# Turn, value and output products one step closer to the scores, the reciprocal ahead of the maxima

## What was changed

In both attentions TensorE turns unit u - 1 instead of u - 2 in step u, multiplies unit u - 2 by the values instead of u - 3, and unit u - 3 by the output weights instead of u - 4. ScalarE's copies and its high part, and VectorE's low part and the addition of a finished batch, move by one unit as well. On VectorE the reciprocal of unit u - 1 now stands ahead of the maxima of unit u. GpSimd's program, the buffers and every operation stay as they are; the loops are one step shorter.

```diff
@@ block.tensor
-            for u in range(G + 4):
+            for u in range(G + 3):
                 b, at = divmod(u, U)
                 if u < G:
                     scores(u)
...
+                if 1 <= u < G + 1:
+                    turn(u - 1)
                 if 2 <= u < G + 2:
-                    turn(u - 2)
-                if 3 <= u < G + 3:
-                    values(u - 3)
-                if u >= 4:
-                    output(u - 4)
+                    values(u - 2)
+                if u >= 3:
+                    output(u - 3)
@@ block.scalar
-            for u in range(G + 3):
+            for u in range(G + 2):
...
-                if 2 <= u < G + 2:
-                    turned(u - 2)
-                if u >= 3:
-                    high_output(u - 3)
+                if 1 <= u < G + 1:
+                    turned(u - 1)
+                if u >= 2:
+                    high_output(u - 2)
@@ block.vector
-            for u in range(G + 4):
+            for u in range(G + 3):
                 b, at = divmod(u, U)
-                if u >= 4:
-                    low_output(u - 4)
-                if b >= 1 and at == 4:
+                if u >= 3:
+                    low_output(u - 3)
+                if b >= 1 and at == 3:
                     add_output(b - 1)
+                if 1 <= u < G + 1:
+                    invert(u - 1)
                 if u < G:
                     maxima(u)
-                if 1 <= u < G + 1:
-                    invert(u - 1)
                 if u + 2 < G:
                     take("Q", u + 2)
```

## The program it belongs to

```python
x = x + _L0_xattn_ref(ctx_512, _layernorm(x), Wq, Wk, gamma_raw)   # top-k mask of similarities
x = x + _L0_ffn_ref(_layernorm(x), ...)    # attention 0: 16 heads of 128, 4 key heads, rope; then 8 experts
x = x + _L1_xattn_ref(_layernorm(x), ctx_512, ctx_512)
x = x + _L1_ffn_ref(_layernorm(x), ...)    # attention 1: 32 heads of 64, 8 key heads; then 8 experts

def attention(x, wq, wk, wv, wo):          # x: rmsnorm of the input
    q, k, v = x @ wq, x @ wk, x @ wv       # by heads; rope on q and k in attention 0
    scores = einsum('bhqd,bhkd->bhqk', q, k) / sqrt(HD)
    probs = softmax(where(causal, scores, min))
    return einsum('bhqk,bhkd->bqhd', probs, v).reshape(b, s, H * HD) @ wo
```

## The kernel as it stood

| | before |
|---|---|
| median of 3 runs | 1432.87 us |
| the profiled execution's own time | 1431.86 us |
| its span | 1430.1 us |
| TensorE matmuls busy (share of the span) | 1096.7 us (77%) |
| VectorE busy | 764.5 us (53%) |
| ScalarE busy | 590.8 us (41%) |
| GpSimd busy | 399.8 us (28%) |
| L778, the division, 192 times | 154.6 us busy, 225.6 us idle before it, ended by the reciprocal L870 |
| L695, the exponents, 384 times | 170.1 us busy, 137.1 us idle before it, ended by the maxima L862 |
| L874, the low part of the output, 96 times | 49.3 us busy, 126.4 us idle before it, 125.7 of them ended by L709 |

### Profiler output for the unedited kernel

One profiled execution on the slowest core, in us unless ns is written; L12 is line 12 of the kernel. 1 busy time (PEld: TensorE's weight loads), 2 busy tenths in 40 slices (PEclk: granted clock), 3 DMA queues, 4 the chain that ended last, 5 costly groups with the idle time before them and its releaser, 6 DMA issues. The chain is left out here.

```text
span 1430.1 us, 23638 instructions
## 1 busy us (share of the span) xinstructions
PE 1096.7 (77%) x6420; PEld 762.0 (53%) x6421; DVE 764.5 (53%) x2643; ACT 590.8 (41%) x1653; POOL 399.8 (28%) x559
## 2 busy tenths in 40 slices
PE   2015999998329997079985999999992499999991
PEld 1004898887325554024424777777762365566650
DVE  5995776764733333578854556565543233333333
ACT  4002555554412221068874667676660122222220
POOL 1502655542340000533216434343333200000004
PEclk9999999999559999559996999999995699999996
DMA  9000000000762002251100000000005702240014
GB/s 355 16 0 1 1 1 1 1 2 1 326 235 111 0 0 90 79 192 52 52 11 1 2 1 2 1 2 1 2 1 217 278 1 87 89 175 1 0 44 129
DMA packets 32467, 91.62 MB, mean 64 GB/s; under 512 B 2432, under 2 KB 26304, under 8 KB 29696
## 3 DMA queue, kind: packets, MB, share of 16 engines
q1 hardware_dynamic: 29312, 82.21, 15.2%
q0 software_dynamic: 3072, 8.39, 1.9%
HBM read 67.00 MB, written 19.40 MB: 60 GB/s over the span
## 5 line engine op out<-in xcount | busy, mean ns | idle before, releaser
L1213 PE MATMUL bank<-ring,e_xf 128*128 x552 | 265.2, 604 | 12.4 <-DVE e_xf L1298 10.9
L695 ACT ACTIVATE a_p<-a_p,a_nmax 128x128 f32<-128x128 f32 (+1 forms) x384 | 170.1, 445 | 137.1 <-DVE a_nmax L862 137.1
L778 POOL TENSOR_TENSOR a_p<-a_p,a_rinv 128x256 f32<-128x256 f32 x192 | 154.6, 826 | 225.6 <-DVE a_rinv L870 225.6
L1264 ACT ACTIVATE e_up<-bank 128x256 f32<-128x256 f32 x138 | 52.9, 383 | 309.0 <-PE bank L1213 309.0
L1304 DVE TENSOR_TENSOR e_hid<-e_up,bank 128x256 f32<-128x256 f32 x138 | 58.1, 421 | 193.0 <-ACT e_up L1264 193.0
L1213 PEld LDWEIGHTS bank<-ring,e_xf 128*128 128x128 f32 x552 | 104.9, 194 | 92.6 <-issue 84.9
L1344 POOL DMA_INDIRECT c_rows<-ys,slot x32 | 30.7, 958 | 416.1 <-PEq L1339 406.9
L862 DVE CUSTOM_DVE_ANT_0 a_p<-bank,con 128x128 f32<-128x128 f32 (+1 forms) x384 | 116.3, 353 | 52.1 <-issue 51.7
L1231 PE MATMUL bank<-ring,e_hidT 128*128 x552 | 142.3, 380 | 2.0 <-ACT e_hidT L1270 2.0
L546 PE MATMUL bank<-a_yb,whi 128*128 128x256 f32 x640 | 135.7, 308 | 9.3 <-POOL wlo L454 6.8
L546 PEld LDWEIGHTS bank<-a_yb,whi 128*128 128x128 f32 x640 | 103.6, 195 | 33.6 <-issue 28.0
(11 more groups left out here) (187 smaller groups left out, 1968.5 us busy)
## 6 DMA issues: line engine op xcount, KB each, us to landing
ring<-wm SPq DMA_DIRECT2D x6, 6144.0 KB, 18.1
wraw<-wa SPq DMA_DIRECT2D x10, 1024.0 KB, 12.4
xs<-zero SPq DMA_DIRECT2D x2, 2944.0 KB, 28.0
k_rep<-ctx_rep SPq DMA_DIRECT2D x4, 1024.0 KB, 7.8
x_xslot<-x_xq SPq DMA_DIRECT2D x16, 256.0 KB, 2.6
ys<-e_acc SPq DMA_DIRECT2D x2, 1536.0 KB, 5.9
e_acc<-xs SPq DMA_DIRECT2D x2, 1408.0 KB, 10.0
keys<-k_part SPq DMA_DIRECT2D x4, 512.0 KB, 2.6
```

The lines of the kernel that those rows point to most:

```text
L695: nc.scalar.activation(p, p, ACT.Exp, scale=-1.0, bias=nmax[u % 3][:, k:k + 1], accum_out=total[u % 3][:, k:k + 1]).then_inc(expd, 1)
L778: nc.gpsimd.tensor_tensor(p, p, r[:, :, k:k + 1].to_broadcast([P, 2, n]), ALU.mult).then_inc(p_ok, 1)
L1213: mm = nc.tensor.matmul(psH[par][:], xf[par][:, k, :], ring[:, bass.ds(w + k * 2 * CF, 2 * CF)], start=(k == 0), stop=(k == KB - 1))
```

## Expected

The prediction took TensorE to bound both attentions, with a loop from turn to turn as the added cost. Its terms, 15.5 + 3.3 + 6 + 3 = 28 us, less overlap 26 us, gave 1459 us, range 1445 to 1470 us.

## On the chip

New time over old: 1.0316, so slower.

| | before | after |
|---|---|---|
| median | 1432.95 us (4 runs) | 1478.26 us (4 runs, 1475.53 to 1480.21) |
| ratio | 1 | 1.0316, 95% interval 1.0298 to 1.0334 |
| span of the profiled execution | 1430.1 us | 1476.0 us |
| matmuls busy, the same 6420 | 1096.7 us | 1112.2 us |
| weight loads of the turn, L587, wait for the division | 7.3 us | 53.4 us |

The kernel is 45 us slower: 15.9 us are lost by the end of attention 0, and 44.0 - 15.9 = 28.1 us in attention 1. Nothing is lost between the two. Behind attention 1 this pair of profiles differs by another 1.9 us, on which no experiment bears.

A forecast was written before the change was run, and what follows sets the result against it.

The forecast's parts named there:

- its sign: Whole kernel: slower by over 0.2%, chance 0.91; within 0.2% 0.05, faster by over 0.2% 0.04.
- TensorE bounds both attentions: Both attentions: TensorE's matmuls fill the time, so only idle drain time can be gained, 0.97 us and little else.
- A loop from turn to turn: Plain steps of attention 1: each turn waits for the one before, 4.53 us against 4.13, 0.40 us a step.
- About 39 plain steps of attention 1: Attention 1, steps without keys or values to cover the loop: about 39 remain, worth 15.5 us.
- In the drain of attention 1: Last three steps of attention 1, short of queries and then scores: about 4.3 us more, less 1 us, entered as 3.3.
- Normalization and addition: Three batches: normalized rows delay the high part, the batch's addition delays the reciprocal, 1 us each, 6 us in all.
- Attention 0 has twice the queries between scores and turn: Attention 0: the middle should be free; only the drain loses, 3 us by the same loop, an estimate.
- Strongest way to the other side: Values and high part finish earlier, reciprocal in time everywhere, only drains shrink by 1 to 3 us: 1430 us, held unlikely.

## Afterwards

### Why the prediction was right in its sign and wrong in its size

The forecast was 1459 us, 1445 to 1470; the kernel took 1478.26 us where it had taken 1432.95. **The main cause:** the change asks for the divided probabilities one step earlier, and work that stands ahead of the division in program order now holds TensorE up: on VectorE the low part of an older output (and a finished batch's addition) ahead of the reciprocal, on GpSimd ten small operations for the next batch's normalization ahead of the division. (The turn is TensorE's transposition of the divided probabilities; an output is stored as a high part, taken by ScalarE, and the low part that remains, taken by VectorE.) With the reciprocal alone put in front of the low part the kernel took 1461.1 us. With the small operations alone moved ahead of the rope, and the moments that they read moved to the head, it took 1463.2 us, and with both 1440.4 us: 38 of the 45 us. The wait of the turn's weight loads for the division shows it in the profile, 7.3 us before and 53.4 us after. The rest is read from the trace of the kernel with both edits and was not tested: the first turn of each attention comes a step too early for the first division, which costs 3.7 us in attention 0 and 4.9 in attention 1, and 3.5 us are lost around ScalarE's normalization in attention 1, while shorter drains give 3.6 us back.

- *TensorE bounds both attentions, the work stays the same, and only the drain can gain.* Right for all but the fills, where TensorE waited 6.0 us for the first division of attention 1 even before. In the drains nothing was gained: in that of attention 1 the turns came every 4.43 to 4.54 us, against 2.46 to 3.42 before.
- *A loop from turn to turn, through values, high part, low part, reciprocal and division, of 4.53 us against a step of 4.13.* Right: 4.49 us measured, and 4.13 again once the reciprocal stood ahead of the low part.
- *About 39 plain steps of attention 1, 15.5 us.* Over-sized. 28 steps showed the loop's interval, at 0.36 us each, 9.9 us; the others counted as plain lie in the fill or next to the normalization, where other waits rule.
- *In the drain of attention 1, 3.3 us.* 2.2 us were lost there: the intervals are longer, as forecast, but the loop has a step less.
- *Normalization and addition, 1 us each in three batches, 6 us.* Under-sized: the step with the addition takes 5.99 us, 1.86 over a plain one before, 5.6 us in three batches, and the steps from there to the keys lose 6.1 us in three batches. They hold ScalarE's normalization and GpSimd's small operations for it. The forecast had no term for the fill of attention 1, which lost 4.4 us. So the errors nearly cancel, and that is luck: 28.1 us measured in attention 1, 24.8 forecast (15.5, 3.3 and 6).
- *Attention 0 has twice the queries between scores and turn, so its middle should be free; only its drain loses, 3 us.* **This is the step that failed.** Attention 0 lost 15.9 us: 7.7 in the fill, 4.3 and 3.0 at the first turns of batches 1 and 2, 0.8 at an addition, and 0.1 in the drain. The argument followed the reciprocal and left out what else GpSimd has in its program: the chain of small operations takes 3.6 us, starts only when the rope's input is there, and ends right before the division. In the kernel before it stands at the same place, and no turn of attention 0 waits behind it, as the turn comes a step later. Moving it gave back 11.2 of the 15.9 us: all 7.3 at those two turns and 3.9 of the fill's 7.7. The rest of the fill has no term in the forecast either. The drain was forecast at 3 us and came out even, since a longer loop and a step less cancel; the 3.1 us that the reciprocal at the front took off attention 0 brought its drain below that of the kernel before.
- *Strongest way to the other side: the reciprocal comes in time everywhere, 1430 us.* It did not; even with both orders changed the kernel took 1440.4 us, 0.5% more than before. That way counted on the drains, which did shrink then, by 2.2 and 1.4 us, but the fills lost more.
- Could the moved reciprocal itself be what costs? No: with it alone put ahead of the maxima in the kernel before, the kernel took 1431.75 us, as before; and with the products moved but the reciprocal left behind the maxima, one run took 1625 us.
- The size of a wait alone was not all of it: after a wait of 2.95 us TensorE's granted clock was 0.57 over the next 4 us, in one of two equal places, and that interval was 1.4 us longer. The Trainium skill says of this, on its page "TensorE: Matmul & The Clock Gate", section "Part 1: The HAM clock gate", that throttled is the default state and activity releases it. The trace agrees in that the clock fell behind the idle stretch and was back at full in the window from 208 us on; behind the other wait it did not fall.
- The busy share misleads here. Matmuls are shown as busy for 1112.2 us after and 1096.7 us before, for the same 6420 of them. The Trainium skill, page "Perfetto Trace Analysis", section "Identifying the Most-Contended Engine", says that matmul busy time is no good measure of how close the engine is to its limit, since pipelined instructions look smaller in the trace. The trace agrees: in attention 1, from the scores of unit 14 to those of unit 62, the clock is at full in both traces and the 1714 matmuls are the same, and they are shown as busy for 211.3 us before and 218.6 us after, where waits part them.

### What to carry to other kernels

When a stage of a pipeline over several engines is moved a step closer to its producer, list for each engine everything that stands in its program between the new release and the new need, also what occurs once in a batch or once at the start: work that was free in the slack of a step becomes a wait as soon as that slack is spent. Look for a circle through the programs (here turn, high part, low part, reciprocal, division, turn) and compare its length with the work of the bounding engine per step. Two operations of one engine that don't need each other can change places where this cuts the circle, as the reciprocal and the low part did here, which took a step from 4.49 back to 4.13 us. If the bounding engine is already full, as TensorE was, a shorter distance can only shorten the drain, and the fill can cost more than that: with both edits the drains gave back 3.6 us and the fills took 8.6.

### What the runs showed of the hardware that was not expected

- Operations of GpSimd on 128 x 2 elements took 0.20 to 0.22 us each, the two powers 0.72 us each, and the ten operations in a chain with semaphores 3.6 us, over twice the division of 128 x 768 elements (1.61 us).
- Two waits of the same length, 2.95 us, had different effects: behind one the granted clock fell to 1.2 GHz, behind the other it stayed at 2.4 GHz. With the reciprocal moved to the front, the same two places showed the same two clocks (0.57 and 1.00). From its length alone such a wait can't be priced to better than 1.4 us.
